# Routing loop of an attention and mixture-of-experts kernel: order of the roots, the choice and the slots, shorter VectorE work, and the work between its two stages

### Which function is being tuned?

```python
def layernorm(x): return (x - mean(x)) / sqrt(var(x) + 1e-5)     # over the features

h  = layernorm(x) @ W                                            # [128, 128, 128]
e  = (h @ a1)[:, :, None] + (h @ a2)[:, None, :]
e  = where(e >= 0, e, 0.2 * e); e = where(adj == 0, -inf, e)
x  = x + softmax(e) @ h

t  = layernorm(x)                                                # input of router and experts
top_p, top_idx = top_k(softmax(t @ Wr + br), 2)
w  = top_p / top_p.sum()
tn = layernorm(t)
y_e = gelu((tn * ln_g[e] + ln_b[e]) @ W1[e] + b1[e]) @ W2[e] + b2[e]
out = x + w[0] * y_top1 + w[1] * y_top2
```

### What was edited?

- The means and variances are no longer made by `bn_aggr` (two times eight instructions a group) but by a few instructions over all groups at once from the even and odd halves that `bn_stats` leaves; the root of an iteration's first and second norm goes into buffers of its parity, without copies.
- On VectorE the roots are interleaved only with the first moments; the choice comes after them in a stream of its own. The slots (`dve_place`) are worked out one iteration later, interleaved with the residual and second moments, and the loop has one iteration more.
- The second norm of all eight graphs is on ACT. The weights of the two choices come from `exp(gap)` and `exp(-gap)` with a signed gap and one reciprocal. A running base of every region replaces the count of rows taken. The ids are written by GpSimd.
- The splitting of the expert weights is done within iterations 4 to 13 of the loop, one expert per iteration. The attention product of a group is issued at the end of its own iteration.
- All 16 scatters are issued in the first block. Zeros behind the regions of the first choices are written there, those of the second choices in the first tiles of the expert stage.

```diff
+                for s in range(1, OCT + 1):
+                    last = nc.tensor.matmul(rank_m[:, s * 2 * E:], ones[:], hot[:, 0:OCT + 1 - s], start=False,
+                                            stop=(s == OCT))
+                last.then_inc(rank_ps, 1)
...
+            def act_norm2(act, j, r):
+                act.wait_ge(root2_ok, j + 1)
+                for h in range(2):
+                    for b in graphs(h):
+                        last = nc.scalar.activation(xh_of(j, b), x1_of(j, b), ACT.Identity,
+                                                    bias=shift[r][:, 1, b:b + 1], scale=root[r][:, 2, b:b + 1])
+                    last.then_inc((xh_ok, xh2_ok)[h], 1)
...
+            def pool_ids(pool, j):
+                if j >= NS:
+                    pool.wait_ge(scattered[j % NS], 16 * OCT * (j // NS))
+                nc.gpsimd.iota(stage[j % NS][:, :, ID:ID + 1].bitcast(I32), pattern=[[N, OCT], [1, 1]], base=j * OCT * N,
+                               channel_multiplier=1).then_inc(id_ok, 1)
...
+                dve.sem_clear(moment2_step)
                 for h in range(2):
                     dve.wait_ge(h_read, 2 * j + h + 1)
                     for b in graphs(h):
-                        chain.mark(nc.vector.bn_stats(bn2[:, b, :], x1_of(j, b)))
-                for b in range(OCT):
-                    dve.wait_ge(moment2_step, b + 1)
-                    last = nc.vector.bn_aggr(mv2[:, b, :], bn2[:, b, :])
-                chain.mark(last)
...
+            def dve_roots(dve, one, two, r):
+                chain = Chain(dve, root_step)
+                n = slice(0 if one is not None else 1, 2 if two is not None else 1)
+                m = slice(n.start, 3 if two is not None else 1)
+                if one is not None:
+                    dve.wait_ge(moment1_step, one + 1)
+                if two is not None:
+                    dve.wait_ge(moment2_step, 1)
+                even, odd = bn[r][:, n, :, 1], bn[r][:, n, :, 4]
+                chain.mark(nc.vector.tensor_tensor(apart[:, n, :], even, odd, ALU.subtract))
+                yield True
+                nc.vector.tensor_tensor(mean[r][:, n, :], even, odd, ALU.add)
+                yield True
+                chain.mark(nc.vector.tensor_tensor(within2[:, n, :], bn[r][:, n, :, 2], bn[r][:, n, :, 5], ALU.add))
                 yield True
                 chain.follow()
...
+                chain.mark(nc.vector.scalar_tensor_tensor(apart[:, n, :], apart[:, n, :], 0.25, apart[:, n, :],
+                                                          ALU.mult, ALU.mult))
+                yield True
+                chain.follow()
+                chain.mark(nc.vector.scalar_tensor_tensor(vari[:, n, :], within2[:, n, :], 1.0 / D, apart[:, n, :],
+                                                          ALU.mult, ALU.add))
+                yield True
+                chain.follow()
+                if two is not None:
+                    nc.vector.tensor_scalar(var[:, 2, :], vari[:, 1, :], 1.0 + EPS, EPS * EPS, ALU.mult, ALU.add)
                     yield True
...
+                chain.mark(nc.vector.tensor_scalar(var[:, n, :], vari[:, n, :], EPS, None, ALU.add))
+                yield True
+                chain.follow()
+                if one is not None and one >= 2:
+                    dve.wait_ge(xn_ok, 2 * one - 2)
+                if two is not None and two >= 2:
+                    dve.wait_ge(xh2_ok, two - 1)
+                chain.mark(nc.vector.tensor_scalar(seed[:, m, :].bitcast(I32), var[:, m, :].bitcast(I32),
...
-            def dve_norm2(dve, j):
-                for b in graphs(0):
-                    last = nc.vector.tensor_scalar(xh_of(j, b), x1_of(j, b),
-                                                   mv2[:, b, 0:1], root[:, 2, b:b + 1], ALU.subtract, ALU.mult)
-                    if b < HALF - 1:
-                        yield True
-                last.then_inc(xh_ok, 1)
...
+                chain.mark(nc.vector.tensor_scalar(sign[:], lower[:], 2.0, -1.0, ALU.mult, ALU.add))
+                yield True
+                chain.follow()
+                if j >= 1:
+                    dve.wait_ge(egap_ok, j)
+                nc.vector.tensor_tensor(gap[:], gap[:], sign[:], ALU.mult).then_inc(gap_ok, 1)
...
             def dve_place(dve, j):
                 r = j % NS
                 chain = Chain(dve, place_step)
...
                 dve.wait_ge(egap_ok, j + 1)
                 chain.mark(nc.vector.tensor_scalar(share[:], egap[:], 1.0, None, ALU.add))
                 yield True
                 chain.follow()
...
+                chain.mark(nc.vector.reciprocal(stage[r][:, :, SLOT2 + 1:WB + 1:WB - SLOT2 - 1], share[:]))
+                yield True
+                dve.wait_ge(rank_ps, j + 1)
+                nc.vector.tensor_tensor(place[:], rank_m[:, 0:2 * OCT * E].rearrange("p (b l) -> p b l", l=2 * E),
+                                        base[:].rearrange("p l e -> p (l e)").unsqueeze(1).to_broadcast([P, OCT, 2 * E]),
+                                        ALU.add).then_inc(place_ok, 1)
+                yield True
+                dve.wait_ge(place_ok, j + 1)
+                nc.vector.tensor_tensor(base[:].rearrange("p l e -> p (l e)"), base[:].rearrange("p l e -> p (l e)"),
+                                        rank_m[:, 2 * OCT * E:], ALU.add).then_inc(rank_read, 1)
+                yield True
+                chain.mark(nc.vector.tensor_tensor(chosen[:], hot[:, 0:OCT].rearrange("p b l e -> p b (l e)"), place[:],
                                                    ALU.mult))
...
+            def act_weights(act, e):
                 act.wait_ge(cols_ok, 1)
...
+                act.wait_ge(raw1_in[e // 2], 16)
+                nc.scalar.activation(w1s[:, e, 0, :], raw1[:, e, :], ACT.Copy,
+                                     scale=cols[:, LG + e:LG + e + 1]).then_inc(high1, 1)
+                act.wait_ge(raw2_in[e // 2], 32)
+                nc.scalar.copy(w2s[:, e, 0, :], raw2[:, e, :]).then_inc(high2, 1)
...
+            def dve_lows(dve, e):
+                dve.wait_ge(high1, e + 1)
+                dve.wait_ge(b1_ps, e + 1)
+                nc.vector.scalar_tensor_tensor(w1s[:, e, 1, :], raw1[:, e, :], cols[:, LG + e:LG + e + 1],
+                                               w1s[:, e, 0, :].bitcast(F32), ALU.mult, ALU.subtract).then_inc(low1, 1)
+                yield True
+                dve.wait_ge(high2, e + 1)
+                nc.vector.tensor_tensor(w2s[:, e, 1, :], raw2[:, e, :], w2s[:, e, 0, :].bitcast(F32),
+                                        ALU.subtract).then_inc(low2, 1)
+                yield True
+            WEIGHTS = 4
...
             def pe_iteration(pe, i, r):
-                if has(i - 1):
-                    pe_attend(pe, i - 1, 1 - r)
                 if has(i + 1):
                     pe_xnT(pe, i + 1)
                 if has(i - 2):
                     pe_xhT(pe, i - 2)
                 if has(i + 1):
                     pe_front(pe, i + 1, 0)
+                if has(i + 1):
+                    pe_front(pe, i + 1, 1)
                 if has(i - 2):
                     pe_logits(pe, i - 2)
-                if has(i + 1):
-                    pe_front(pe, i + 1, 1)
                 if has(i):
                     pe_prT(pe, i)
+                    pe_attend(pe, i, r)
                 if has(i - 2):
                     pe_ranks(pe, i - 2)
...
                     act_wh(act, i + 1, 1 - r, 1)
                 if has(i):
                     act_prT(act, i)
+                if has(i + 2):
+                    act_norm1(act, i + 2, r)
+                if has(i - 1):
+                    act_norm2(act, i - 1, r)
                 if has(i - 2):
                     act_gap(act, i - 2)
-                if has(i + 2):
-                    act_norm1(act, i + 2)
-                if has(i - 1):
-                    act_norm2(act, i - 1)
-                if i in (NO - 1, NO):
-                    act_weights2(act, half_of_experts[i - NO + 1])
+                if 0 <= i - WEIGHTS - 1 < E:
+                    act_weights(act, i - WEIGHTS - 1)
             def dve_iteration(dve, i, r):
                 if has(i):
                     dve_scores(dve, i)
                 elif has(i - 1):
                     dve_last_sums(dve, i - 1)
+                streams = []
                 if has(i - 1):
-                    dve_residual(dve, i - 1)
-                    dve_moments2(dve, i - 1)
-                if i in (NO, NO + 1):
-                    dve_weights2(dve, half_of_experts[i - NO])
+                    streams.append(dve_residual(dve, i - 1, r))
+                if has(i - 3):
+                    streams.append(dve_place(dve, i - 3))
+                alternate(*streams)
                 streams = []
                 if has(i + 3):
                     streams.append(dve_moments1(dve, i + 3, 1 - r))
                 if has(i + 2) or has(i - 1):
```

(82 more changed lines are left out.)

229 lines of the change are left out of this document (73 added, 156 removed).

### Where does the old version spend its time?

The page is one execution under the profiler, slowest core; times in us unless marked ns, Lnnn a source line. Parts: engine busy times, 40 slices in busy tenths (PEclk is TensorE's granted clock), DMA queues, the critical chain, the costliest instruction groups (busy, mean ns, idle before and its releaser), DMA issues.

```text
span 874.8 us, 19477 instructions
## 1 busy us (share of the span) xinstructions
PE 723.1 (83%) x4114; PEld 601.6 (69%) x4114; DVE 704.4 (81%) x2835; ACT 576.5 (66%) x1220; POOL 435.2 (50%) x447
## 2 busy tenths in 40 slices
PE   2887877787785460799999999999999999999990
PEld 1666766676675460588888888877888888888870
DVE  5689999999999890488888888877788878878870
ACT  2677767766775220577777777777777777777760
POOL 0004543453454613055655656666666657666663
PEclk9999999999997555799999999999999999999995
DMA  8612232421121286455674776788666556455320
GB/s 209 201 38 74 98 123 74 135 75 61 51 82 66 80 265 215 126 161 178 224 232 163 229 253 187 252 273 285 216 221 207 173 165 218 130 183 154 113 70 17
DMA packets 98785, 137.29 MB, mean 157 GB/s; under 512 B 11349, under 2 KB 79503, under 8 KB 98720
## 3 DMA queue, kind: packets, MB, share of 16 engines
q1 hardware_dynamic: 78944, 93.60, 34.6%
q0 software_dynamic: 18304, 42.39, 13.7%
q10 hardware_dynamic: 1472, 0.60, 0.3%
HBM read 53.19 MB, written 55.57 MB: 124 GB/s over the span
## 4 chain that ended last, share of the span: by engine, by line
PE 44%; issue 4%; SPq 4%; DMA 3%; POOL 3%; DVE 3%; ACT 1%; ACTq 0%; POOLq 0%; DVEq 0%
PE ps_l L1123 19%; PE ps_l L1135 18%; PE ps_x L1112 3%; PE ps_y L1144 3%; POOL out L1210 1%; SPq L1240 1%; DMA xs<-first_rows 1%; DVE hs L1192 1%; DMA second_rows<-xs 1%; SPq L1239 1%; POOL first_rows L111 1%; SPq L106 1%; DVE xs L1202 1%; DVE hs L1184 1%; DMA xs<-second_rows 1%
## 5 line engine op out<-in xcount | busy, mean ns | idle before, releaser
L1123 PE MATMUL ps_l<-xT,w1c 128*128 128x512 f32 x912 | 244.3, 403 | 2.1 <-DVE xT L1177 1.5
L111 POOL DMA_INDIRECT first_rows<-stage x128 | 126.3, 987 | 218.9 <-DVE stage L772 155.7
L1135 PE MATMUL ps_l<-hs,w2c 128*128 128x512 f32 x912 | 229.3, 400 | 0.0
L1192 DVE TENSOR_TENSOR hs<-hf,hs 128x512 fp32r<-128x512 f32 x304 | 211.0, 700 | 10.3 <-ACT hs L1164 2.2
L1216 POOL DMA_INDIRECT second_rows<-xs x152 | 152.7, 1005 | 121.2 <-DVE xs L1202 84.3
L1157 ACT ACTIVATE hf<-ps_l,bias 128x512 f32<-128x512 f32 x304 | 195.1, 689 | 21.8 <-DVE hs L1192 10.5
L1210 POOL DMA_INDIRECT out<-xs x152 | 154.2, 1015 | 87.8 <-DVE xs L1202 48.9
L1123 PEld LDWEIGHTS ps_l<-xT,w1c 128*128 128x128 f32 x912 | 166.9, 190 | 36.1 <-issue 2.9
L1135 PEld LDWEIGHTS ps_l<-hs,w2c 128*128 128x128 f32 x912 | 166.0, 189 | 32.6
L1184 DVE CAST hs<-hf 128x512 fp32r<-128x512 f32 x152 | 78.6, 517 | 76.7 <-ACT hf L1157 74.2
L1170 ACT ACTIVATE yT<-ps_l,bias 128x512 f32<-128x512 f32 x76 | 52.4, 690 | 99.9 <-PE ps_l L1135 99.9
(11 more groups left out here) (157 smaller groups left out, 999.2 us busy)
## 6 DMA issues: line engine op xcount, KB each, us to landing
xs<-first_rows SPq DMA_DIRECT2D x38, 520.0 KB, 4.0
xs<-second_rows SPq DMA_DIRECT2D x38, 516.0 KB, 3.9
w1c<-w1s SPq DMA_DIRECT2D x31, 512.0 KB
w2c<-w2s SPq DMA_DIRECT2D x31, 512.0 KB, 3.0
tok<-in_x SPq DMA_DIRECT2D x15, 512.0 KB, 5.0
first_rows<-zeros SPq DMA_DIRECT2D x8, 520.0 KB, 4.3
second_rows<-zeros SPq DMA_DIRECT2D x8, 516.0 KB, 5.7
second_rows<-xs POOLq DMA_INDIRECT x152
```

What stands on the lines that cost most here:

```text
L111: nc.gpsimd.indirect_dma_start(out=firsts_dram, out_offset=bass.IndirectOffsetOnAxis(ap=stage[r][:, b, SLOT1:SLOT1 + 1].bitcast(I32), axis=0),
L1123: last = nc.tensor.matmul(ps_l1[c][:], w1c[r][:, a, c * P:(c + 1) * P], xT[r][:, b, :], start=(n == 0), stop=(n == 2))
L1135: last = nc.tensor.matmul(ps_l2[:], w2c[r][:, a, c * D:(c + 1) * D], hs[r][:, b, c, :], start=(c == 0 and n == 0), stop=(c == HC - 1 and n ...
L1192: nc.vector.tensor_tensor(hs[q % 2][:, 1, c, :], hf[c][:], hs[q % 2][:, 0, c, :].bitcast(F32), ALU.subtract).then_inc(low_ok, 1)
```

### How fast was the old version?

| what | value |
|---|---|
| time, median of 3 runs | 880.68 us (878.29 to 880.78) |
| profiled execution: its own time | 876.57 us |
| profiled execution: its span | 874.8 us |
| VectorE busy, 140 to 180 us (loop) | 38.70 us of 40 |
| ScalarE busy, same stretch | 27.47 us of 40 |
| TensorE matmul busy, same stretch | 32.28 us of 40 |
| VectorE busy, 320 to 350 us (between the stages) | 8.58 us of 30 |
| TensorE matmul busy, same stretch | 3.32 us of 30, granted clock 0.50 |
| TensorE matmul busy, 350 to 874 us (experts) | 493.76 us of 524, granted clock 0.97 |
| GpSimd, idle before the scatters over the whole span | 218.9 us, most of it until a slot reduction of VectorE |

### What did the forecast say?

VectorE was taken to bound the loop, a serial chain the gap, TensorE the experts. Loop some 3 us earlier, "its tail 2 us more", gap 22 to 23 us saved: in sum 27 us, 854 us, 8 times in 10 between 844 and 864.

### Faster or slower?

Run time went up by 2.9%.

| | before | changed |
|---|---|---|
| time, median of four | 880.66 us (878.29 to 880.78) | 904.55 us (902.27 to 910.15) |
| ratio | | 1.0289 (1.0252 to 1.0325) |
| profiled execution: time / span | 876.57 / 874.8 us | 902.99 / 901.1 us |

The kernel is slower by 2.9%. The span falls into stretches, each read from one profiled execution; that of the kernel before lies 4 us under its median, so the differences by stretch add up to somewhat more than the 23.9 us between the medians. The borders of the stretches can be read off the timeline: the reciprocal of the softmax sums that opens VectorE's part of iteration 1, and the one of iteration 15, the last reduction to slots, and TensorE's first transpose of the expert stage.

The account below looks back on a forecast made before the run.

Parts of the forecast that it names:

- In the loop VectorE sets the pace, ScalarE has about a quarter of its time free: Routing loop: VectorE is busy nearly without a break and bounds it, while ScalarE has about a quarter of its time free.
- The way to a slower kernel: Loop: ScalarE, with more norms and weights, delivers exponentials late; VectorE waits 2.5 us an iteration for slots; 885 us; chance 0.03 slower.
- 1 us less VectorE time an iteration: Loop: 1 us less in each of twelve iterations, 0.5 us more in each of the last three, 11 us.
- The cost of taking roots and choice apart: Loop, VectorE: roots and choice no longer interleaved, so dependent instructions stand alone; some 2.5 us more.
- 3.5 us of work: Loop, VectorE: four norms, sixteen bn_aggr and some ten small instructions net of six new ones go, a group.
- 0.6 us from the hidden slots: Loop, VectorE: slots now hidden under the residual return 0.6 of the 2.5 us lost by separating roots and choice.
- 8 us for the remainders in the loop: Weight remainders, 5.39 us for eight and as much for the other matrix, move into the loop and cost 8 us there.
- 22 to 23 us from the gap: Between last slots and first expert transpose: second zeros and last remainders go, scatter beside the plan; 45 us becomes about 22.
- The expert stage stays as it is.: Expert stage: bound by TensorE, no change in its time.
- 3 us off the loop: Loop: ends some 3 us earlier, from 11 us gained and 8 us for the remainders moved in.
- 2 us off its tail: After the loop's end: the prediction's words are "its tail 2 us more".

### Why was the prediction wrong?

The forecast was 854 us, 844 to 864, with a chance of 0.03 for slower; measured were 904.55 us.

**The main cause** is the second norm of all eight graphs on ScalarE. ScalarE and TensorE wait for each other in a ring: ScalarE for TensorE's transposes and products, TensorE for ScalarE's copies out of PSUM. The norms stand in ScalarE's queue ahead of the copy that frees the PSUM banks for TensorE's next transposes, so TensorE stands idle there for 2.2 to 4.3 us in place of 1.4 us. In nine of twelve iterations it then runs at a granted clock of 0.50, for 5.7 us in the one read closely, on just the transposes and front products that come before the logits VectorE waits for; in the kernel before this happened in two of twelve. VectorE's waits for other engines rose from 1.1 to 27.5 us in the last twelve iterations. With four of the eight norms back on VectorE they were 0.2 us, the loop was 17.1 us shorter and the kernel took 887.7 us. With the eight norms alone added to the kernel before, the loop was 37.8 us longer and the kernel took 916.3 us. The share of the clock was shown by ten useless multiplications in TensorE's idle time: in the changed kernel its clock in the loop rose from 0.85 to 0.95, the loop fell by 20.0 us, and the kernel took 883.8 us. It is a share only: with the eight norms alone on the kernel before, 18 such multiplications held the clock at 1.00 and gave back 11.9 of the 37.8 us.

The norms do not explain all of it. Of the 39.0 us that the loop grew, 26.4 are these waits, 10.0 are VectorE's own time (what is left of the last twelve iterations when its waits are taken off) and 2.6 lie in the first two iterations. With the four norms back, and with the ten multiplications, the loop was still 21.9 and 19.0 us longer than before. The other part that costs by itself is the choice taken apart from the roots: alone on the kernel before, it made the loop 23.5 us longer and the kernel 909.4 us. The parts do not add, since VectorE's own time is hidden where it waits. No run put the choice back among the roots in the changed kernel, so what that would give back there is open.

**"In the loop VectorE sets the pace, ScalarE has about a quarter of its time free"** was the step that failed. It was true of the kernel before and was carried over. ScalarE's free time was not spare. In the last twelve iterations of the kernel before ScalarE waited 37.4 us for TensorE and 14.0 us for VectorE, and TensorE waited 17.3 us for ScalarE's copy at another point of the same ring. Adding 1.6 us of norms an iteration to that ring made the ring the limit, at 27.5 us of waits of VectorE in twelve iterations where the sum had nothing. TensorE's clock, 0.98 in these iterations before, was not looked at as something that the change could move.

**The way to a slower kernel** was named, at 2.5 us of waits an iteration and 885 us, and its waits came about: 27.5 us are 2.3 us in each of twelve iterations. The 0.03 it was given was far too little. It also named the place wrongly: 25.4 us of the waits are for the logits and 2.1 us for the exponentials that the slots need. And it took the VectorE time saved for granted, which is part of why the kernel took 904.6 and not 885 us.

**1 us less VectorE time an iteration** was a second step that failed. Measured: none. With the expert weights moved behind the loop VectorE's own time was 16.8 us an iteration, against 16.6 before. The cost of taking roots and choice apart was sized well: estimated at 2.5 us, it was 2.1 us an iteration in the run with that part alone. The gains on the other side were put at 3.5 us of work and 0.6 us from the hidden slots; if the parts add, both together gave about 1.9. For the four norms the shortfall can be read: in the kernel before, taking them off VectorE shortened its own time by 0.8 us an iteration, though they are 1.4 us of busy time. They had been interleaved with the slots, and the likely reading is that they covered the latencies there. For the `bn_aggr` and the small instructions no run shows it one by one.

**8 us for the remainders in the loop.** As VectorE's own time this was right: 7.8 us. With the weights behind the loop it was 12.7 us shorter all the same, and the gap 5.1 us longer. Of the rest, 3.2 us are waits: ScalarE's 1.3 us for an expert stand in the same ring, and the sum had nothing for them. The other 1.7 us lie in the first two iterations, which work on no weights, and stay unexplained.

**22 to 23 us from the gap.** Right in kind: 44.9 us became 25.2, so 19.7 us. The term was over-sized by 3 us. What remains are seven first zeros (10.6 us to issue), the weight loads behind them and the first row load (3.69 us).

**"The expert stage stays as it is."** It got 5.7 us longer. All seven measured kernels that write the zeros behind the second choices' regions in the expert stage show 525.7 to 530.4 us for it, the four that do not 520.4 to 523.1 us. In the changed kernel TensorE waits 3.48 us for a row load while zeros are being written:

```profile
406.95 0.72 PE L1091 MATMUL ps_x<-ident,xs 128*128 128x128 f32 x4 [3.48 <-DMA xs<-first_rows]
```

In all, TensorE's waits for row loads behind the first one are 4.8 us in the changed kernel and 1.5 us in the kernel before, 3.3 us of the 5.7. That the zeros cause it is likely from this but was not isolated by a run of its own.

In sum the measured terms are +39.0 (loop), +0.9 and +0.4, -19.7 (gap) and +5.7 (experts), +26.3 us of span; the forecast had 3 us off the loop, 2 us off its tail (its sum of 27 us needs them as a saving, and no reason is given for them), 22 us off the gap and nothing for the experts.

### What carries over to other kernels?

Free time of an engine that only hands work back and forth with another is not room for more work: before moving work to it, follow the ring of waits through both engines for one iteration, with the new durations in it, and see what idle time it leaves on TensorE ahead of its longest dependent stretch. If that idle time grows, price the stretch behind it at both clock levels. And count a removed small instruction in interleaved streams at the time it really frees: where it hid a neighbour's latency, that is less than its length, and here separating the streams cost about as much as all the removed instructions gained.

### What did the runs show of the hardware?

- TensorE's granted clock went to 0.50 for 5.4 us after an idle time of 2.98 us in a loop in which it is otherwise busy, and stayed at 1.00 after 1.42 us and after 1.81 us. The length of the idle time does not settle it alone: behind equal ones of 1.4 us the clock fell in two of twelve iterations, behind equal ones of 2.98 us in all twelve, and in the changed kernel it stayed at 1.00 behind 3.34 us in two iterations and fell behind 2.21 us in another. The page "TensorE: Matmul & The Clock Gate" of the Trainium skill, section "HAM oscillation", describes a matmul kernel that waits for its loads in every tile and starts each tile at the low clock. The trace with the eight norms alone agrees, 0.50 behind 2.98 us idle in every iteration, with another engine's copy in the place of the load.
- A low clock cost time only where others waited for the work. With the choice apart on the kernel before, and with four norms back on VectorE in the changed kernel, the granted clock of the loop was 0.86 too, while VectorE waited 0.2 us or less for other engines in twelve iterations.
- Ten fp32 multiplications of 128 columns, 2.45 us in an iteration, were worth 21 us of the kernel. They take 0.24 us each and are recorded as two passes. Twenty-four of them were worth nothing: the clock rose as well, but the transposes came later, and ScalarE's wait for them rose from 9.8 to 26.7 us in twelve iterations.
- A small VectorE instruction that waits for the one directly before it starts 0.20 to 0.26 us after it; in interleaved streams three were started in 0.29 us. Taking two chains apart, with the same instructions, cost 23.5 us of loop. The page "VectorE: DVE Perf Modes" of the Trainium skill, section "The DRAIN you can't avoid", reports eight copies that took the same time with a semaphore after each as with one after the last only, and says that the semaphore costs nothing extra there. No run here leaves a semaphore out; what these runs price is the wait for the instruction directly before.
